# First expert layer's setup: six low halves and the rows' one-hot on GpSimd, the vector engine's last low halves behind the token list

**Profile.** The page is one execution under the profiler, slowest core; times in us unless marked ns, Lnnn a source line. Parts: engine busy times, 40 slices in busy tenths (PEclk is TensorE's granted clock), DMA queues, the critical chain, the costliest instruction groups (busy, mean ns, idle before and its releaser), DMA issues. The chain is left out here.

```text
span 1053.2 us, 19288 instructions
## 1 busy us (share of the span) xinstructions
PE 714.0 (68%) x6945; PEld 522.9 (50%) x6946; DVE 734.9 (70%) x1420; ACT 644.0 (61%) x1170; POOL 345.6 (33%) x260
## 2 busy tenths in 40 slices
PE   3884651540895222179998669767765898999983
PEld 2562320220674111169998534324444466888883
DVE  4397989996798989944443466886988884545442
ACT  1367838998785645245554359578974652766762
POOL 6710910000000000157776334580002002577752
PEclk9786555555898655589999979555556899999997
DMA  4133760000651038433443357371003922234321
GB/s 103 10 100 97 210 195 0 16 8 8 211 165 47 0 111 277 161 76 57 60 60 46 52 211 279 127 287 41 2 1 126 338 105 58 44 52 59 50 43 23
DMA packets 61591, 103.12 MB, mean 98 GB/s; under 512 B 9646, under 2 KB 43586, under 8 KB 61522
## 3 DMA queue, kind: packets, MB, share of 16 engines
q1 hardware_dynamic: 45138, 85.67, 24.3%
q0 software_dynamic: 16384, 16.53, 10.4%
HBM read 74.29 MB, written 27.87 MB: 97 GB/s over the span
## 5 line engine op out<-in xcount | busy, mean ns | idle before, releaser
L2030 PE MATMUL m_pu<-m_xgT,m_w 128*128 128x256 f16 (+1 forms) x1380 | 140.4, 261 | 2.6 <-DVE m_xgT L2153 2.6
L2049 PE MATMUL m_py<-m_w,m_hT 128*128 x1404 | 128.3, 248 | 2.3 <-issue 1.0
L2030 PEld LDWEIGHTS m_pu<-m_xgT,m_w 128*128 x1380 | 119.8, 100 | 16.5 <-DVE m_xgT L2153 3.4
L2049 PEld LDWEIGHTS m_py<-m_w,m_hT 128*128 128x128 f16 x1404 | 114.9, 99 | 7.4 <-issue 2.2
L2153 DVE COPY m_xgT<-m_px 128x768 f16<-128x768 f16 (+1 forms) x46 | 22.9, 497 | 120.1 <-PE m_px L1998 120.1
L2120 ACT ACTIVATE m_pu<-m_pu,m_b,m_unit 128x256 f32<-128x256 f32 (+1 forms) x138 | 63.9, 509 | 63.8 <-PE m_pu L2030 62.4
L2161 DVE SCALAR_TENSOR_TENSOR m_hT<-m_pu,m_unit,m_hT 128x512 f16<-128x512 f32 (+1 forms) x138 | 86.0, 663 | 18.1 <-ACT m_hT L2113 18.0
L939 ACT ACTIVATE a_ex<-a_v,a_nb 128x256 bf16<-128x256 f16 x192 | 94.3, 492 | 6.1 <-DVE a_nb L963 6.1
L796 PE MATMUL a_pp<-a_room 16*128 16x256 bf16 x240 | 56.1, 411 | 40.8 <-DVE a_v L951 31.8
L2113 ACT ACTIVATE m_hT<-m_pu,m_unit 128x512 f16<-128x512 f32 (+1 forms) x138 | 81.5, 635 | 0.0
L1964 POOL DMA_INDIRECT m_xg<-xn_d,m_token x70 | 69.8, 998 | 33.4 <-issue 20.3
(11 more groups left out here) (437 smaller groups left out, 1696.3 us busy)
## 6 DMA issues: line engine op xcount, KB each, us to landing
a_room<-in_m_w SPq DMA_DIRECT2D x8, 768.0 KB, 4.2
m_stage<-in_m_w SPq DMA_DIRECT2D x8, 768.0 KB, 5.1
hv_raw<-in_m_w SPq DMA_DIRECT2D x8, 768.0 KB, 5.7
w1h_d<-hv_parts SPq DMA_DIRECT2D x8, 768.0 KB, 4.0
m_w<-w1h_d SPq DMA_DIRECT2D x8, 768.0 KB, 8.1
a_room<-in_m_w SPq DMA_DIRECT2D x8, 576.0 KB, 3.8
m_stage<-in_m_w SPq DMA_DIRECT2D x8, 576.0 KB, 4.8
hv_raw<-in_m_w SPq DMA_DIRECT2D x8, 576.0 KB, 5.8
```

What stands on the lines that cost most here:

```text
L2030: last = nc.tensor.matmul(pu[:, u, q // 2, (q % 2) * w:(q % 2 + 1) * w], w1_bytes[:, bass.ds(e * (2 * W) + up_place(wpart, tail, q), 2 * P ...
L2049: last = nc.tensor.matmul(py[:, j * D:(j + 1) * D], hT[:, u, hpart, q * w + j * P:q * w + (j + 1) * P], w2_bytes[:, bass.ds(e * (2 * FC * ...
```

**Timings so far.**

- median of 3 runs: 1059.39 us (1054.14 to 1062.35)
- profiled execution: 1054.96 us, span 1053.2 us
- PE busy: 714.0 us (68%)
- DVE busy: 734.9 us (70%)
- ACT busy: 644.0 us (61%)
- POOL busy: 345.6 us (33%)

**Computes.**

```python
def _L0_ffn_ref(inputs, router_w, w1, w2):
    x = inputs.reshape(-1, D)
    probs = jax.nn.softmax(x @ router_w.T, axis=-1)
    weights, sel = jax.lax.top_k(probs, 2)
    ...
    ys = jax.vmap(lambda w1e, w2e: jax.nn.gelu(toks @ w1e) @ w2e)(w1, w2)
    res = ys[expert_flat, jnp.arange(cap)] * gate[:, None]
    out = jnp.zeros((N, D)).at[token_idx].add(res)
h = h + _L0_ffn_ref(_layernorm(h, axis=-1), router_w, w1, w2)
```

**Patch.**

- GpSimd makes the low halves of pieces 2, 3, 5, 6, 8 and 9: ScalarE first writes the scaled weights back into the staging buffer (a second pass over the piece), and GpSimd subtracts the high half.
- GpSimd makes layer 0's rows' one-hot, in 32 operations of 128x128 in place of one of VectorE's of 128x4096, between its low halves 3 and 5. TensorE's list product waits for it.
- VectorE keeps ten low halves; 0, 1, 4 and 7 stay ahead of the token list, 10 to 15 are made behind it.
- SyncE stores all normalised rows before it issues piece 4; ScalarE makes the high halves of 0 to 3 later, between and behind its copies of the transposed rows.
- The row numbers are float32 in place of float16, and in layer 1 the one-hot stays on VectorE but is made in 32 operations as well.

```diff
--- before.py
+++ after.py
@@ -1422,7 +1422,8 @@
         got = (c.sem(f"{L}f_got0"), c.sem(f"{L}f_got1"))
         based = c.sem(f"{L}_based")
         with ExitStack() as s1:
-            stage = None if layer else c.sb(f"{L}_stage", [P, 4, W], F32, s1)
+            STAGES = 4
+            stage = None if layer else c.sb(f"{L}_stage", [P, STAGES, W], F32, s1)
             early = c.sb(f"{L}_early", [P, 2, NT * D], F32, s1)
             xn = early[:, 0].rearrange("p (t d) -> p t d", t=NT)
             x16 = early[:, 1].bitcast(F16).rearrange("p (t d) -> p t d", t=NT)
@@ -1458,7 +1459,7 @@
             col = c.sb(f"{L}_col", [P, 2 * NT], F32, s1)
             single = c.sb(f"{L}_single", [P, 2 * NT], F32, s1)
             col16 = c.sb(f"{L}_col16", [P, 2 * NT], F16, s1)
-            row16 = c.sb(f"{L}_row16", [P, 2 * NT], F16, s1)
+            row = c.sb(f"{L}_row", [P, 2 * NT], F32, s1)
             gates = c.sb(f"{L}_gates", [P, 2, NT], F32, s1)
             gate16 = c.sb(f"{L}_gate16", [P, 2, 2 * NT], F16, s1)
             rhot = (c.sb(f"{L}_rhot", [P, 2 * NT, P], F16, s1)[:] if layer else
@@ -1473,8 +1474,9 @@
             pv = pm[:, 1, (NT + 1) * E:(NT + 1) * E + NV * COLS].rearrange("p (v n) -> p v n", v=NV)
             tokened = c.sem(f"{L}r_tokened")
             sh = Shared(c, a, early, pu, xT, b2, ones, s1) if layer else None
-            stage_in = [c.sem(f"{L}_stage_in{b}") for b in range(4)]
-            high, low, loaded, ready = (c.sem(f"{L}_{n}") for n in ("high", "low", "loaded", "ready"))
+            stage_in = [c.sem(f"{L}_stage_in{b}") for b in range(STAGES)]
+            high, scaled, low_p, low_v, loaded, ready, ranked, hot = (
+                c.sem(f"{L}_{n}") for n in ("high", "scaled", "low_p", "low_v", "loaded", "ready", "ranked", "hot"))
             (spread, rooted, normed, xhigh, xlow, turned, kept_a, kept_v, stored, rsplit, scored, chain, leveled,
              raised, chosen, placed, marked, listed) = (
                 c.sem(f"{L}r_{n}") for n in ("spread", "rooted", "normed", "xhigh", "xlow", "turned", "kept_a", "kept_v",
@@ -1494,13 +1496,23 @@
             PIECES = 0 if layer else 2 * E
             WIDTH = (W, FC * D)
 
+            POOLED = (2, 3, 5, 6, 8, 9)
+            VECTORED = (0, 1, 4, 7, 10, 11, 12, 13, 14, 15)
+
             def piece(n):
 
                 e, down = n // 2, n % 2
                 w = WIDTH[down]
                 dst = (w1, w2)[down]
-                return (stage[:, n % 4, 0:w], dst[:, 0, e * w:(e + 1) * w], dst[:, 1, e * w:(e + 1) * w],
+                return (stage[:, n % STAGES, 0:w], dst[:, 0, e * w:(e + 1) * w], dst[:, 1, e * w:(e + 1) * w],
                         (up_scale, down_scale)[down])
+
+            def wait_low(eng, n):
+
+                if n in POOLED:
+                    eng.wait_ge(low_p, POOLED.index(n) + 1)
+                else:
+                    eng.wait_ge(low_v, VECTORED.index(n) + 1)
 
             def load_halves(sp, e):
                 for down, dst in enumerate((w1, w2)):
@@ -1513,23 +1525,32 @@
             def load_piece(sp, n):
                 if n >= PIECES:
                     return
-                if n >= 4:
-                    sp.wait_ge(low, n - 3)
-                sp.dma_start(piece(n)[0], a[f"{L}_w2" if n % 2 else f"{L}_w1"][n // 2]).then_inc(stage_in[n % 4], 16)
+                if n >= STAGES:
+                    wait_low(sp, n - STAGES)
+                sp.dma_start(piece(n)[0], a[f"{L}_w2" if n % 2 else f"{L}_w1"][n // 2])\
+                  .then_inc(stage_in[n % STAGES], 16)
 
             def split_high(act, n):
                 if n >= PIECES:
                     return
                 src, hi, lo, scale = piece(n)
-                act.wait_ge(stage_in[n % 4], 16 * (n // 4 + 1))
+                act.wait_ge(stage_in[n % STAGES], 16 * (n // STAGES + 1))
                 act.activation(hi, src, ACT.Identity, scale=scale).then_inc(high, 1)
+                if n in POOLED:
+                    act.wait_ge(high, n + 1)
+                    act.activation(src, src, ACT.Identity, scale=scale).then_inc(scaled, 1)
 
             def split_low(dve, n):
                 if n >= PIECES:
                     return
                 src, hi, lo, scale = piece(n)
                 dve.wait_ge(high, n + 1)
-                nc.vector.scalar_tensor_tensor(lo, src, scale, hi, ALU.mult, ALU.subtract).then_inc(low, 1)
+                nc.vector.scalar_tensor_tensor(lo, src, scale, hi, ALU.mult, ALU.subtract).then_inc(low_v, 1)
+
+            def pool_low(pool, n):
+                src, hi, lo, _ = piece(n)
+                pool.wait_ge(scaled, POOLED.index(n) + 1)
+                nc.gpsimd.tensor_tensor(lo, src, hi, ALU.subtract).then_inc(low_p, 1)
 
             if not layer:
                 c.retire()
@@ -1539,6 +1560,16 @@
                 def _(pool):
                     if layer:
                         sh.prepare(pool)
+                    else:
+                        for n in POOLED[0:2]:
+                            pool_low(pool, n)
+                        pool.wait_ge(ranked, 1)
+                        for m in range(2 * NT):
+                            last = nc.gpsimd.tensor_scalar(rhot[:, m, :], iota16[:], row[:, m:m + 1], None,
+                                                           ALU.is_equal)
+                        last.then_inc(hot, 1)
+                        for n in POOLED[2:]:
+                            pool_low(pool, n)
                     pool.wait_ge(tokened, 1)
                     gather(pool, 0)
                     gather(pool, 1)
@@ -1553,10 +1584,8 @@
                         sh.load_biases(sp)
                         for e in range(3):
                             load_halves(sp, e)
-                    for n in range(4):
+                    for n in range(STAGES):
                         load_piece(sp, n)
-                    load_piece(sp, 4)
-                    load_piece(sp, 5)
 
                     def store_rows(i):
                         sp.wait_ge(xlow, 2 * i + 2)
@@ -1567,13 +1596,9 @@
                         sp.dma_start(total_d[512 * i:512 * (i + 1)].rearrange("(t p) d -> p t d", p=P),
                                      c.h[:, 4 * i:4 * i + 4, :]).then_inc(based, 16)
 
-                    store_rows(0)
-                    store_rows(1)
-                    load_piece(sp, 6)
-                    load_piece(sp, 7)
-                    store_rows(2)
-                    store_rows(3)
-                    for n in range(8, PIECES):
+                    for i in range(4):
+                        store_rows(i)
+                    for n in range(STAGES, PIECES):
                         load_piece(sp, n)
                         if 9 <= n < 13:
                             store_base(n - 9)
@@ -1626,6 +1651,8 @@
                             sh.step(pe, down, m)
                     for m in range(2 * NT):
                         if m == 0:
+                            if not layer:
+                                pe.wait_ge(hot, 1)
                             pe.wait_ge(marked, 1)
                         if m == NT:
                             if layer:
@@ -1657,21 +1684,24 @@
 
                     x_high(0)
                     x_high(1)
-                    for n in range(2):
-                        split_high(act, n)
                     if layer:
                         sh.weights_high(act, 0)
-                    x_high(2)
-                    keep(0)
-                    x_high(3)
-                    for n in range(2, 4):
-                        split_high(act, n)
-                    if layer:
+                        x_high(2)
+                        keep(0)
+                        x_high(3)
                         sh.weights_high(act, 1)
-                    for g in (2, 4, 6):
-                        keep(g)
-                    for n in range(4, 7):
-                        split_high(act, n)
+                        for g in (2, 4, 6):
+                            keep(g)
+                    else:
+                        x_high(2)
+                        keep(0)
+                        x_high(3)
+                        keep(2)
+                        split_high(act, 0)
+                        keep(4)
+                        keep(6)
+                        for n in range(1, 4):
+                            split_high(act, n)
                     if layer:
                         for m in range(4):
                             sh.relu(act, m)
@@ -1693,7 +1723,7 @@
                         sh.high(act, 22)
                         sh.relu(act, 23)
                         sh.high(act, 23)
-                    for n in range(7, PIECES):
+                    for n in range(4, PIECES):
                         split_high(act, n)
 
                 @block.vector
@@ -1740,14 +1770,10 @@
                         link(v.tensor_tensor(rw[:], rw[:], rwp[:, :, r, :], ALU.subtract))
```

(26 more changed lines are left out.)

**After the run.** The edit cost 1.4% of the run time.

The changed kernel took 1073.48 us (median of 10 runs, 1068.53 to 1077.16), the kernel before 1057.54 us beside it: ratio 1.0144, 95% interval 1.0113 to 1.0174; the medians lie 16 us apart. The prediction was 1056 us, with the most likely outcome within 1% of the kernel before.

A forecast was written before the change was run, and what follows sets the result against it. VectorE alone was taken to set the token list, which gates the experts' loop; nearly 17 us removed, mostly lost to slower GpSimd and a longer relay, left the setup 1 to 4 us shorter: 1056 us, between 1048 and 1063.

The forecast's parts named there:

- VectorE relieved of 17 us ahead of the token list: In the setup, eight low halves (12.4 us) and the one-hot (4.42 us) leave VectorE's way to the list: nearly 17 us.
- a setup 1 to 4 us shorter: The setup block was to end 1 to 4 us sooner, not 17; 7 us if a compare takes only 0.45 us.
- The forecast end of the setup: After piece 13's load and high half, VectorE's low halves 13 to 15 were to end near 449 us.
- A low half of 1536 columns on GpSimd: In the setup, each of GpSimd's low halves was put at about 3 us.
- Layer 1's split one-hot: On VectorE in layer 1, put at plus or minus 1 us, partly in slack.
- the way to a slower end: GpSimd's compares cost 1 us each, one-hot at 439, setup ends about 460, 1068 us; slower by over 1% had chance 0.07.
- The rank: In the setup on VectorE, put at about 407 us by subtracting the removed work; the 32 compares then start.
- A compare: GpSimd's 128x128 compare in the setup, estimated at 0.65 us with a gap, from a 128x120 operation of 549 ns; 32 take 21 us.
- The one-hot: On GpSimd in layer 0's setup, done near 428 us, behind VectorE's column marks at about 424; list near 432 to 433.
- GpSimd's four low halves behind the one-hot: Low halves 5, 6, 8 and 9, about 3 us each, end at 440, before four gathers end at 445 to 446.
- The rest: After low half 9: piece 13's load 5.1 us, high half up to 1.57, VectorE's low halves 13 to 15, ending near 449.
- the experts' loop itself and the rest are unchanged: Behind the setup, the experts' loop and all else were to stay unchanged, apart from layer 1's split one-hot.

**Why the prediction was wrong.**

The prediction saw VectorE relieved of 17 us ahead of the token list, gave most of it back to a relay through GpSimd, and forecast a setup 1 to 4 us shorter and everything behind it unchanged. Measured was a setup 9.8 us longer and an experts' loop 5.5 us longer, and the time went from 1057.54 to 1073.48 us, 16 us. The forecast end of the setup, 449 us in the trace before, is 66.4 us after its start; measured were 79.4, so 13 us are to be explained there.

**What held.** VectorE alone set the list before, GpSimd's program puts the compares, then low halves, then the gathers, and late loads wait for GpSimd's low halves: all this is in the traces. A low half of 1536 columns on GpSimd took 3.10 us, as taken from its like. Layer 1's split one-hot, put at plus or minus 1 us, took 5.2 us in place of 4.4. That the slower engine might turn the gain round was named as the way to a slower end (compares of 1 us each, 1068 us) but given a chance of 7%.

**First step that failed: the two engines were costed as if they ran side by side.** The rank (each token's place within its expert, from which the one-hot of the rows is made) was put at 24 us after the setup's start and came after 28, because two steps of VectorE's stood while GpSimd made its first low halves (0.18 us became 1.29, 0.49 became 2.60, together 3.2 us). Without these it would have come at 24.6, so the new order of stores, loads and high halves cost nothing up to there. A compare was put at 0.65 us, 21 us for the 32, from a single row; with VectorE idle it took 0.58, but between VectorE's operations the 32 took 25.4 us, 0.79 each. The price of one was fair; what the sum lacked was the other engine (25.4 less 32 times 0.58 is 6.9 us). This is the main cause of the outcome in the setup: work given to GpSimd is paid for on VectorE and the other way round. The two hold-ups, 3.2 and 6.9 us, made the one-hot 10.1 us later than it would have been without them, and low halves, loads and VectorE's last pieces stood behind it. If all of that reached the end of the setup, which is an estimate, it is the whole of the 9.8 us. With the one-hot back on VectorE and the six low halves still on GpSimd, VectorE's operations were held up by 12.6 us while GpSimd subtracted, against 12.4 us of low halves saved; the list was ready 60.8 us after the start, as before, and the setup 4.1 us longer than before, since six low halves in place of four then stood behind it, the last two waiting for their loads. With the one-hot alone on GpSimd its compares took 0.93 us each, 29.8 in all, to spare VectorE 4.4; the list came 5.8 us later and the setup was 5.9 us longer. So each part alone is a loss. That the two add up to 10.0 us, near the 9.8, proves nothing more: in the changed kernel the list came only 1.5 us late, and the loads behind it set the end. The new order of stores, loads and high halves was not run by itself.

The Trainium skill's page "SBUF — State Buffer", section "Who interferes with whom", says that VectorE and GpSimd share a pair of SBUF ports as an exclusive lock: an operation of VectorE with two inputs in SBUF, or in a two-port mode, and one of GpSimd that reads SBUF block each other fully. The trace agrees: the operations that were held have two SBUF tiles as inputs or are a cast and scalar operations, 0.17 us turned into up to 4.51. VectorE's searches kept their 0.16 us beside GpSimd's first low half. The operation of 4.51 us was held longer than any single GpSimd subtraction took (3.10 us): it did not get in between two that stood back to back.

**Second: the tail was sized with free engines as well.** The one-hot was put at 45 us after the start and was ready at 53. Low half 5 stood behind it and freed the buffer for piece 9, whose load had waited 25.6 us, with seven pieces still to come. GpSimd's four low halves behind the one-hot then took 11.6 us, as the 12 of the forecast. The rest was put at 9 us (one load of 5.1 us, a high half, three low halves) and took 14.5: from 420 to 440 us the DMA engines had moved nothing, and from 445 to 460 us they were busy throughout, at 351 to 405 GB/s, with the late pieces and SyncE's stores of the rows `h`, and ScalarE waited 1.0 to 1.6 us for every piece from 10 to 14. That the transfers set the end is read from the trace; no run tried it. The last low half ended 79 us after the start. So the 13 us are 3.4 at the rank, 4.4 in the compares and 5.5 in this rest, less 0.4 in the four low halves. Was it only the order in GpSimd's program? No: with the low halves ahead of the compares (a single run) the list came at 74.3 us and the setup took 86.8. GpSimd's added work took 41.6 us in the changed kernel, hold-ups included, and could begin only 18.5 us after the start; before, the list was ready at 60.8.

**Third: "the experts' loop itself and the rest are unchanged".** The loop took 162.45 us in place of 156.98. At its end GpSimd makes an all-reduce for the next layer. Before, it ran right behind the last scatter; after, GpSimd stood idle for 6.13 us ahead of it, and there the trace has an instruction, MODIFY_POOL_CONFIG, that the kernel before does not have at this place. The kernel before with one subtraction of four columns added on GpSimd in the setup had the same wait (6.21 us) and a loop of 160.38 us, ratio 1.0043 (1.0016 to 1.0071); with 38 memsets added instead the all-reduce was not late, and the loop took 158.41 us (a single run). The changed kernel with an extra all-reduce behind the setup's gathers, where GpSimd was free, had a loop of 158.10 us. So it is shown that a subtraction between two all-reduces makes the second wait about 6 us; with compares alone on GpSimd it waited 5.97. What this costs is read best at the loop's end. From the start of the last scatter to the next block's first memset it took 10.1 to 10.2 us in the three profiles without the wait (the kernel before, the memsets, the extra all-reduce) and 14.3 to 14.5 in the five with it, so 4.2 us of the loop's 5.5 are this. The stretch ahead of that scatter took 146.8 us before and 148.0 after, and 145.9 to 148.3 over all eight profiles: the remaining 1.2 us are within the spread from one profile to the next.

The Trainium skill's "GPSIMD Engine Reference", section "Instruction dispatch", gives about 6 us for the first call to freshly loaded code, as the gap behind MODIFY_POOL_CONFIG; the trace agrees with 6.13 us of idle time.

**What to carry to other kernels.**

An idle GpSimd is not free room for VectorE's work: before moving an operation there, ask what VectorE runs at that time, and count the hold-up on both engines, not only the duration of the moved operation alone. Here the load buffers that GpSimd freed late left the DMA engines idle for 20 us and pushed the later transfers together at the end of the setup; neither of the two orders tried in GpSimd's program made its added work fit. And a subtraction or compare on GpSimd between two all-reduces made the second wait some 6 us in this kernel, 4.2 of which reached the time of the loop; an extra all-reduce where GpSimd waited anyway took that wait out of the loop.

**What the runs showed of the hardware that was not expected.**

- GpSimd's subtraction (3.10 us for 128x1536) held small operations of VectorE that take 0.2 us alone, so that they took 1.3 to 4.5 us, one of them across the boundary between two subtractions that stood back to back. Such time counts as VectorE's busy time: in the setup 13.7 us of work were given away, and the busy time fell from 63.98 to 62.45 us.
- GpSimd's compare of 128x128 in float16: one each 0.58 us with VectorE idle, 0.93 on average beside VectorE's full program (all low halves kept there), single ones up to 2.24 us.
- A single subtraction of four columns on GpSimd made the next all-reduce wait 6.21 us; 38 memsets and the many indirect DMAs of the loop did not.
